# Attention over graph edges: the running maximum kept in PSUM, with ScalarE's products moved to one PSUM bank

## The edit

The new maximum is written to a PSUM tile `top_ps`, from which the subtraction reads it; ScalarE copies it to the next chunk's slot 8 after the exponentials. `wa_ps` shrinks from two banks to one, so TensorE fills it once for each of ScalarE's two slots: the second fill waits for the first slot's products and is placed behind the first half of `add`.

```diff
-        wa_ps = s.ps("wa_ps", [P, 2, 2 * C2])
+        wa_ps = s.ps("wa_ps", [P, 2 * C2])
+        top_ps = s.ps("top_ps", [P, 2, D, D])
...
-                def weigh_act(k, b):
+                def weigh_act(k, b, r):
                     pe.wait_ge(ea_t_ready, k + 2)
-                    pe.wait_ge(wa_used, k + 1)
-                    for r in range(2):
-                        mm = pe.matmul(wa_ps[:, r, :], ea_t[:, b % 2, 2 * PAIRS_DVE + r, :], w6[:], start=True, stop=True)
-                    mm.then_inc(wa_done, 1)
+                    pe.wait_ge(wa_used, k * 2 + (r + 1))
+                    pe.matmul(wa_ps[:], ea_t[:, b % 2, 2 * PAIRS_DVE + r, :], w6[:], start=True, stop=True).then_inc(wa_done, 1)
...
                             weigh(k + b, b, 2)
-                            weigh_act(k + (b + 1), b + 1)
+                            weigh_act(k + (b + 1), b + 1, 0)
                             add(k + b, 0)
                             weigh(k + (b + 1), b + 1, 0)
+                            weigh_act(k + (b + 1), b + 1, 1)
                             add(k + b, 1)
...
                 def weigh_rows(k, b):
-                    act.wait_ge(wa_done, k + 1)
                     act.wait_ge(sums_done, k + 1)
                     for r in range(2):
+                        act.wait_ge(wa_done, k * 2 + (r + 1))
                         for i in range(D):
                             mul = act.activation(e12[:, b % 4, 2 * PAIRS_DVE + r, i].rearrange("p a j -> p (a j)"),
-                                                 wa_ps[:, r, i * 2 * D:(i + 1) * 2 * D], ACT.Copy,
+                                                 wa_ps[:, i * 2 * D:(i + 1) * 2 * D], ACT.Copy,
                                                  scale=hs[:, b % EA_SETS, 2 * PAIRS_DVE + r, i:i + 1])
-                    mul.then_inc(wa_used, 1)
+                        mul.then_inc(wa_used, 1)
                 def exps(k, b):
...
                         act.activation(rows, rows, ACT.Exp).then_inc(exped, 1)
+                    act.activation(e12[:, (b + 1) % 4, CHUNK, :, 1, :], top_ps[:, b % 2], ACT.Copy).then_inc(top_kept, 1)
...
-                    dve.wait_ge(wa_used, k + 2)
+                    dve.wait_ge(wa_used, k * 2 + 3)
+                    dve.wait_ge(top_kept, k + 1)
...
-                    top = e2(k + 1, CHUNK, CHUNK + 1)
-                    c.step(dve.tensor_tensor(top, grid[:, 0:1], e2(k, CHUNK, CHUNK + 1), ALU.max))
+                    top = top_ps[:, bass.ds(k % 2, 1)]
+                    c.publish(dve.tensor_tensor(top, grid[:, 0:1], e2(k, CHUNK, CHUNK + 1), ALU.max), top_ready, k + 1)
                     all_slots = e2(k, 0, CHUNK + 1)
                     dve.tensor_tensor(all_slots, all_slots, top.broadcast_to([P, CHUNK + 1, D, D]), ALU.subtract).then_inc(subbed, 1)
...
                         def swap():
                             top = e2(k, CHUNK, CHUNK + 1)
+                            dve.wait_ge(top_kept, k + 1)
                             ct.step(dve.tensor_copy(top_all[:, bass.ds(was, 1)], top))
```

More of the change, by code:

```diff
@@ L1619, in stage_attention @@
             s.sem, ("subbed", "exped", "num_ready", "scaled", "sums_done", "stored", "sums_zero"))
-        wa_done, wa_used = s.sem("wa_done"), s.sem("wa_used")
+        wa_done, wa_used, top_ready, top_kept = s.sem("wa_done"), s.sem("wa_used"), s.sem("top_ready"), s.sem("top_kept")
         gathered = [s.sem(f"gathered{b}") for b in range(2)]
@@ L1755, in _ @@
                     turn(k + 1, 1)
-                    weigh_act(k, 0)
+                    weigh_act(k, 0, 0)
                     weigh(k, 0, 0)
+                    weigh_act(k, 0, 1)
                     weigh(k, 0, 1)
@@ L1865, in _ @@
             def _(dve):
-                free(dve, counts_ready, ea_t_ready, sums_done, sums_done, sums_done, exped, exped, wa_used,
+                free(dve, counts_ready, ea_t_ready, sums_done, sums_done, sums_done, exped, exped, wa_used, top_kept,
                      *[w_used] * (PAIRS_DVE * EA_SETS), *[w_done] * (2 * PAIRS_DVE))
@@ L1995 @@
 ATT_LOADS = 19
-ATT_STEPS = 4
+ATT_STEPS = 3
 END_STEPS = 5 + 3 + 4 + 1 + 8 + 2
```

## The program it belongs to

```python
w_m = (efeat @ W_msg + b_msg).reshape(E, in_f, -1)
w_a = (efeat @ W_attn + b_attn).reshape(E, in_f, -1)
h_src = feat[src][:, :, None]
e1 = w_m * h_src
e2 = w_a * h_src
seg_max = jax.ops.segment_max(e2, dst, num_segments=N)
ex = jnp.exp(e2 - seg_max[dst])
denom = jax.ops.segment_sum(ex, dst, num_segments=N)
attn = ex / denom[dst]
ft = jax.ops.segment_sum(e1 * attn, dst, num_segments=N)
return ft.sum(axis=1)
```

## Baseline

| what | value |
|---|---|
| median of three runs | 3900.58 us |
| the profiled execution: its time, its span | 3897.27 us, 3895.6 us |
| busy in the span: TensorE, VectorE, ScalarE, GpSimd | 2728.5, 2622.6, 1672.7, 2518.3 us |
| mean granted TensorE clock | 0.869 of full speed |
| first and last subtraction of the attention (L1942) begin at | 2213.7 and 3832.4 us |

### One profiled run, no edit

One profiled execution on the slowest core, in us unless ns is written; L12 is line 12 of the kernel. 1 busy time (PEld: TensorE's weight loads), 2 busy tenths in 40 slices (PEclk: granted clock), 3 DMA queues, 4 the chain that ended last, 5 costly groups with the idle time before them and its releaser, 6 DMA issues. The chain is left out here.

```text
span 3895.6 us, 61640 instructions
## 1 busy us (share of the span) xinstructions
PE 2728.5 (70%) x16391; PEld 1504.8 (39%) x16392; DVE 2622.6 (67%) x4446; ACT 1672.7 (43%) x5461; POOL 2518.3 (65%) x2433
## 2 busy tenths in 40 slices
PE   0008577925988889888885377778877777787773
PEld 0007577813544445554453133333333333333331
DVE  6529633214666666666654588888888888888884
ACT  3405544102222222222221366666666666666661
POOL 4040144437777777777774788888888877777772
PEclk9999977757999999999998688888888888888886
DMA  7100010035666666666662111011111001001100
GB/s 263 35 9 0 14 47 8 8 32 144 170 174 167 170 172 172 169 173 167 164 175 73 28 17 16 15 16 16 16 16 15 16 16 16 15 16 15 16 14 12
DMA packets 154108, 272.56 MB, mean 70 GB/s; under 512 B 82849, under 2 KB 101778, under 8 KB 152483
## 3 DMA queue, kind: packets, MB, share of 16 engines
q0 software_dynamic: 98784, 237.54, 25.4%
q1 hardware_dynamic: 53579, 18.26, 2.1%
q10 hardware_dynamic: 1688, 16.01, 1.0%
HBM read 245.69 MB, written 26.75 MB: 70 GB/s over the span
## 5 line engine op out<-in xcount | busy, mean ns | idle before, releaser
L1688 POOL DMA_INDIRECT att_hs<-h_table,att_ids x896 | 1150.8, 1284 | 294.6 <-issue 270.9
L1323 POOL DMA_INDIRECT shf_rows<-sheaf_table,shf_ids x896 | 887.0, 990 | 300.3 <-issue 292.6
L1738 PE MATMUL att_sum_ps<-att_e,all_const 128*128 x1808 | 969.8, 687 | 115.5 <-DVE att_sum_ps L1902 115.5
L1815 ACT ACTIVATE att_e<-att_wa_ps,att_hs 128x32 f32<-128x32 f32 x3584 | 649.3, 402 | 197.9 <-PE att_wa_ps L1723 197.9
L1373 PE MATMUL shf_sum_ps<-shf_rows,shf_spread_msg 128*128 x1792 | 711.0, 532 | 2.8 <-DVE shf_spread_msg L1524 2.8
L1738 PEld LDWEIGHTS att_sum_ps<-att_e,all_const 128*128 128x128 f32 x1808 | 390.4, 222 | 613.6 <-issue 597.3
L1920 DVE TENSOR_TENSOR att_e<-att_w_ps,att_hs x336 | 405.3, 1218 | 136.3 <-PE att_w_ps L1730 94.6
L1373 PEld LDWEIGHTS shf_sum_ps<-shf_rows,shf_spread_msg 128*128 128x128 f32 x1792 | 328.2, 198 | 219.5 <-issue 64.0
L1824 ACT ACTIVATE att_e<-att_e 128x1024 f32<-128x1024 f32 x224 | 247.9, 1153 | 222.3 <-DVE att_e L1942 222.3
L1730 PE MATMUL att_w_ps<-att_w,att_ea_t 128*128 128x512 bf16 x672 | 212.4, 400 | 183.8 <-DVE att_e L1920 183.8
L1942 DVE TENSOR_TENSOR att_e<-att_e x112 | 286.5, 2558 | 3.9
(11 more groups left out here) (351 smaller groups left out, 3781.7 us busy)
## 6 DMA issues: line engine op xcount, KB each, us to landing
ea_parts<-early_ea_parts ACTq DMA_DIRECT2D x11, 1420.0 KB
shf_rows<-sheaf_table,shf_ids POOLq DMA_INDIRECT x896
att_hs<-h_table,att_ids POOLq DMA_INDIRECT x896
early_ea<-in_edge_attr SPq DMA_DIRECT2D x11, 568.0 KB, 10.4
sheaf_table<-n_hot SPq DMA_DIRECT2D x25, 204.0 KB, 1.9
chunk_lists<-off_no_lists SPq DMA_DIRECT2D x2, 972.0 KB
shf_flat<-chunk_lists POOLq DMA_DIRECT2D x2, 972.0 KB, 5.7
att_flat<-chunk_lists POOLq DMA_DIRECT2D x2, 972.0 KB, 5.4
```

Source lines behind the costliest of these rows:

```text
L1323: pool.indirect_dma_start(rows[:, q, e, :], None, g.table_d[:], bass.IndirectOffsetOnAxis(ids[:, q, e:e + 1], 0)).then_inc(gathered[q % 2] ...
L1688: pool.indirect_dma_start(hs[:, q % EA_SETS, e, :], None, g.h_d[:], bass.IndirectOffsetOnAxis(ids[:, q % EA_SETS, e:e + 1], 0)).then_inc(g ...
L1738: mm = pe.matmul(sum_ps[:], g.const[:, C_EYE:C_EYE + P], slots(k + 3, r, r + 1).rearrange("p r i a j -> p (r i a j)"), start=False, stop=F ...
L1815: mul = act.activation(e12[:, b % 4, 2 * PAIRS_DVE + r, i].rearrange("p a j -> p (a j)"), wa_ps[:, r, i * 2 * D:(i + 1) * 2 * D], ACT.Copy ...
```

## A guess before measuring

The prediction took GpSimd's gathers and VectorE's chunk to be close, neither alone setting the end. A 45 us gain from freed gathers, less 25 us for ScalarE and TensorE, gave 20 us less: 3880 us, range 3825 to 3930.

## On the chip

Run time went up by 0.73%.

The changed kernel takes 3921.34 us (median of six runs, 3916.64 to 3933.79) against 3896.93 us for the kernel before; the ratio is 1.0073, with a 95% interval of 1.0059 to 1.0087. It is slower by 0.73%, some 28 us; the two medians lie 24 us apart. The profiled execution took 3916.64 us. Its attention, from the first subtraction to the last, takes 1645.0 us (2206.8 to 3851.8) where it took 1618.7 us: the loss lies there.

What follows compares the result with a forecast made beforehand.

Steps and rivals of the forecast that it cites:

- Neither queue alone sets the end: In the attention, GpSimd's back-to-back gathers and VectorE's chunk of about 12 us lie close, so neither alone sets the end.
- I put the gain at 45 us: Gain from freed gathers: 45 us, as little of the 213 us lies on the path that sets the end.
- the lower clock behind a change of tile: Part of VectorE's 94.6 us idle ended by TensorE comes from this clock; faster gathers don't remove it.
- The freed gathers themselves: Gathers inside the subtraction are no longer held: 1.9 us a chunk, 213 us over 112 chunks; subtraction stays at 2.56 us.
- 25 us were put against the gain: Cost of ScalarE's wait and copy and TensorE's longer path: 0.2 us a chunk, 25 us in all.
- ScalarE's longer loop: A copy of about 0.4 us and waiting for the second fill grow ScalarE's loop to about VectorE's 12 us.
- one matmul, 0.3 us: TensorE's path to the next product grows by one matmul, 0.3 us.
- The way to the other side that was named, 3965 us: ScalarE and TensorE become the longer loop: 0.6 us a chunk, no gain from gathers, 3965 us; slower overall had 0.23.

## Review

### Why the forecast of a small gain was wrong

**The measured outcome and its main cause.** The change was forecast to bring the 3900.6 us measured till then down to 3880 us, and made the kernel slower, 3921 us (ratio 1.0073). TensorE adds a chunk's eight slots in two halves, once VectorE has rescaled the sums. The main cause of the loss is one matmul of ScalarE's weights that TensorE used to make while it had to wait for these rescaled sums, and that the change puts between the two halves. With this matmul alone put there, its result used by nobody, ScalarE not waiting for it and the maximum in PSUM, the kernel took 3929.0 us; with it ahead of the sums and all else alike, 3889.3 us. The traces show two ways in which its place costs time. It makes the way from half to half 0.22 us longer (5.66 to 5.88 us in most chunks), and VectorE waits for the weights that TensorE makes behind the second half. And where it stands there, more chunks run the first half of their sums partly at the lower granted clock (94 of 111 after the change, 80 before). VectorE's wait for TensorE lies in those chunks alone: of the 86 chunks without a change of tile it stands in 65 before (94.6 us) and in 74 after (131.0 us), all of them such chunks.

**"Neither queue alone sets the end" was right in the wrong way.** The prediction took the queues of GpSimd and VectorE to lie so close that neither alone sets the end. GpSimd's gathers followed one another with 0.30 us between them, and this was read as a queue close to the limit. It wasn't: with the gathers' mean down from 1284 to 1004 ns and TensorE's order untouched, the kernel took 3889.3 us against 3893.7 us (ratio 0.9988, 0.9975 to 1.0001), and GpSimd waited 287.7 us for buffers. Buffers for four chunks lay between the gathers and their use, and no wait of VectorE in the trace ends with a gather; a queue that never waits may be only just fast enough.

**The step that failed: "I put the gain at 45 us".** About half of the 94.6 us that VectorE waited for TensorE was put down to late gathers, the rest to the lower clock behind a change of tile. With the gathers freed the wait was 102.5 us: none of it came from them. It came from the loop of VectorE and TensorE: rescaled sums, first half of the sums, weights, second half, weights, product, and round again. In most chunks, and not only behind a change of tile, the first half runs partly at the lower granted clock and takes 5.39 us instead of 3.69; the 65 such chunks without a change of tile took 13.71 us on average before, the other 21, in which VectorE didn't wait for TensorE, 12.42 us. What was left of the gain is some 5 us, and from nothing to 10 by its interval. It need not be the gathers' either: with the maximum in PSUM VectorE's wait in front of its last maximum also fell, from 31.7 to 15.5 us; why was not tried.

**The freed gathers themselves were forecast rightly.** 213 us of GpSimd's stalls were expected to go; its gathers of `h` lost 251 us (1150.8 to 899.5 us busy), and the subtraction stayed at 2.55 us. The Trainium skill, "SBUF — State Buffer", section "Who interferes with whom", says that a VectorE instruction with two inputs in SBUF contends with a GpSimd instruction that reads SBUF, and that one with at most one such input (outside the two-port modes) doesn't. The trace agrees: a gather inside the subtraction took 2.85 us with both operands in SBUF, and 0.94 us with one of them in PSUM. But as said, freeing them was worth next to nothing.

**The loss: the right size, in part by luck.** 25 us were put against the gain, for ScalarE's longer loop and for one more matmul on TensorE's path; the one-bank part alone, with the maximum left in SBUF, cost 0.59% (0.41 to 0.76), some 23 us. The "one matmul, 0.3 us" was a part that counts, 0.22 us as measured. That more chunks would run at the lower clock wasn't forecast. The other part, ScalarE's wait for the second fill and its longer loop, came true and cost nothing: with ScalarE made to wait 334 us ahead of its second slot, and TensorE's order as before, the kernel took 3891.4 us (ratio 0.9991, 0.9978 to 1.0004). Its exponentials came 1.4 us later in most chunks, and VectorE's products still began 1.1 us after the first of them had ended.

**The way to the other side that was named, 3965 us.** It let ScalarE and TensorE together become the longer loop with no gain from the gathers. The second half came true and TensorE did hold VectorE, but through its own order, not through ScalarE, and by 0.31 us a chunk: the 86 chunks without a change of tile took 13.39 us on average before and 13.70 us after, 26.5 us in all, which is the whole growth of the attention.

**The sum of the parts, and what it leaves open.** 0.22 us over 111 chunks would be 24 us, but it counts only where VectorE waits; the chunks with a change of tile took 18.7 us before and after. Of the 26.5 us, about 11.5 come from nine more chunks with sums at the lower clock (13.71 us each where the others took 12.42), and 18 from such chunks' getting 0.24 us longer; the 12 others took 0.26 us less, 3 us in all. In the two kernels that differ in this one matmul's place alone, the chunks without a change of tile took 38 us more in all, and more than half of that, some 20 us, goes with 13 more chunks with sums at the lower clock. These splits are of one execution each; but of these two kernels, the one with the matmul moved had a mean granted clock of 0.864 to 0.865 of full speed in all six executions, and the other one 0.868 to 0.871 in all ten. Why the lower clock then comes more often was not tried.

### What to carry to other kernels

A matmul made while TensorE waited for another engine cost nothing here; before moving one, look at what TensorE waits for at the old place and who waits for TensorE at the new one, and not only at the engine that uses its result. Ask as well what granted clock the stretch behind it will have: here, of the chunks without a change of tile, those whose sums ran partly at the lower clock were the only ones in which VectorE waited for it. A queue that shows no waits is not thereby the limit: make it faster alone, and see whether the waits of the engine behind it shrink or only its own waits appear. When a change needs room that forces another one on the kernel, time the two apart: here one brought nothing that could be told from noise and the other cost some 23 us.

### What the runs showed of the hardware

TensorE's granted clock falls inside the sums, while TensorE is busy. Windows of one microsecond of the kernel after (window, its length, busy time of TensorE, weight loads, VectorE, ScalarE and GpSimd, granted clock, DMA share, GB/s):

```profile
2944.00:2945.00 1.00, 0.00 (x0) 0.00 (x0) 1.00 (x2) 0.96 (x2) 0.71 (x1) 1.00 0.13 8
2945.00:2946.00 1.00, 0.64 (x2) 0.35 (x3) 1.00 (x2) 0.48 (x3) 0.77 (x1) 1.00 0.00 0
2946.00:2947.00 1.00, 1.00 (x3) 0.50 (x3) 1.00 (x2) 1.00 (x7) 0.00 (x0) 0.89 0.48 118
2947.00:2948.00 1.00, 1.00 (x2) 0.33 (x1) 1.00 (x2) 1.00 (x8) 0.57 (x1) 0.50 0.12 46
...
2950.00:2951.00 1.00, 1.00 (x4) 0.37 (x3) 0.79 (x3) 0.00 (x0) 0.82 (x1) 0.91 0.13 8
```

TensorE idled 1.68 us, resumed at 2945.1 at the full clock (1.00, 2.4 GHz), and fell to half (0.50, 1.2 GHz) just before 2947, to return to full just after 2950. The first half of the sums takes 5.39 us instead of the 3.69 us of a chunk at the full clock. In the chunk shown, all of TensorE's idle time lies before the fall, but the slow matmuls stand behind it, on the path that VectorE waits for; the cost of the lower clock shows on another row than the idle time.
